# First batch of a four-layer conditional residual chain: LoRA products, last L2 downs, bias and mask steps in another order

**Trace summary.** How to read it: one execution, slowest core, us unless ns; L and a number is a source line. 1 busy time by engine, 2 the same in 40 slices (tenths; PEclk the granted TensorE clock), 3 DMA queues, 4 the chain that set the end, 5 groups by cost and what they waited for, 6 DMA issues and landing times.

```text
span 497.9 us, 6496 instructions
## 1 busy us (share of the span) xinstructions
PE 491.8 (99%) x2196; PEld 405.6 (81%) x2196; DVE 353.9 (71%) x573; ACT 174.7 (35%) x272; POOL 2.2 (0%) x8
## 2 busy tenths in 40 slices
PE   7999999999999999999999999999999999999997
PEld 6788887888888888888888888888888888888885
DVE  4887998568676878675768678765866764666664
ACT  5646232325342333234443323332434122333330
POOL 0010000000000000000000000000000000000000
PEclk9999999999999999999999999999999999999999
DMA  8833422221313102311323110313222200130001
GB/s 288 351 97 111 136 78 85 91 101 63 128 64 105 43 0 68 122 63 64 126 71 119 42 42 17 110 63 126 63 82 107 81 26 1 63 121 6 0 1 42
DMA packets 9953, 41.94 MB, mean 84 GB/s; under 512 B 1744, under 2 KB 1744, under 8 KB 9936
## 3 DMA queue, kind: packets, MB, share of 16 engines
q1 hardware_dynamic: 8208, 37.79, 21.8%
q10 hardware_dynamic: 1728, 3.93, 2.3%
HBM read 39.62 MB, written 2.10 MB: 84 GB/s over the span
## 4 chain that ended last, share of the span: by engine, by line
PE 95%; DVE 3%; DMA 1%; issue 1%; SPq 0%; DVEq 0%
PE act_ps L211 10%; PE act_ps L213 9%; PE lin_ps L211 9%; PE lin_ps L213 9%; PE act_ps L212 9%; PE lin_ps L212 9%; PE out_ps L213 8%; PE out_ps L211 8%; PE out_ps L212 8%; PE aux_ps L211 1%; PE aux_ps L213 1%; PE aux_ps L212 1%; DMA w_raw<-w_dram 1%; PE aux_ps L372 1%; PE aux_ps L381 1%; PE aux_ps L386 1%
## 5 line engine op out<-in xcount | busy, mean ns | idle before, releaser
L457 ACT ACTIVATE act_out<-act_ps 128x512 f32<-128x512 f32 x96 | 57.4, 598 | 254.7 <-PE act_ps L213 247.3
L513 DVE SCALAR_TENSOR_TENSOR hid_f<-act_out,cur_mix,lin_ps 128x512 f32<-128x512 f32 x64 | 47.9, 748 | 73.2 <-PE lin_ps L213 73.2
L526 DVE TENSOR_TENSOR hid_l<-hid_f,hid_h 128x512 fp32r<-128x512 f32 x112 | 77.6, 693 | 3.9
L432 DVE TENSOR_TENSOR ring_l<-raw,ring_h 128x768 fp32r<-128x768 f32 x80 | 76.1, 951 | 0.1
L426 ACT ACTIVATE ring_h<-raw 128x768 fp32r<-128x768 f32 x80 | 66.8, 838 | 0.0
L524 DVE CAST hid_h<-hid_f 128x512 fp32r<-128x512 f32 x112 | 47.9, 427 | 4.6
L211 PE MATMUL act_ps<-x_h,ring_h 128*128 128x512 f32 x128 | 50.7, 396 | 0.0
L213 PE MATMUL act_ps<-x_l,ring_h 128*128 128x512 f32 x128 | 49.9, 390 | 0.0
L211 PE MATMUL lin_ps<-x_h,ring_h 128*128 128x512 f32 x128 | 49.9, 390 | 0.0
L213 PE MATMUL out_ps<-hid_l,ring_h 128*128 128x512 f32 x128 | 49.8, 389 | 0.0
L212 PE MATMUL act_ps<-x_h,ring_l 128*128 128x512 f32 x128 | 49.8, 389 | 0.0
(11 more groups left out here) (180 smaller groups left out, 805.9 us busy)
## 6 DMA issues: line engine op xcount, KB each, us to landing
raw<-w_dram SPq DMA_DIRECT2D x44, 768.0 KB, 4.4
w_raw<-w_dram SPq DMA_DIRECT2D x4, 512.0 KB, 7.1
out_dram<-out_sb ACTq DMA_DIRECT2D x8, 256.0 KB, 2.0
x_f<-x_dram ACTq DMA_DIRECT2D x3, 512.0 KB, 4.1
x_f<-x_dram SPq DMA_DIRECT2D x2, 256.0 KB, 9.0
const_sb<-consts_dram SPq DMA_DIRECT2D x1, 258.0 KB, 6.8
out_sb<-consts_dram ACTq DMA_DIRECT2D x1, 256.0 KB, 2.8
const_sb<-consts_dram SPq DMA_DIRECT2D x1, 256.0 KB, 7.8
```

The source lines that it names most:

```text
L432: eng.tensor_tensor(l, src, h.bitcast(F32), ALU.subtract).then_inc(weight_split, 1)
L457: nc.scalar.activation(act_out[:, par, :], act_ps[par][:, :], ACT.Gelu_apprx_tanh).then_inc(act_done, 1)
L513: ins = nc.vector.scalar_tensor_tensor(out=hid_f[:, par, :], in0=act_out[:, par, :], scalar=cur_mix[:, e:e + 1], in1=lin_ps[par][:, :], op ...
L526: nc.vector.tensor_tensor(hid_l[:, buf, :], hid_f[:, par, :], hid_h[:, buf, :].bitcast(F32), ALU.subtract).then_inc(hid_split, 1)
```

**Starting point.**

| | before |
|---|---|
| median of 3 runs | 499.9 us (499.79 to 500.21) |
| the profiled execution's own time | 499.87 us |
| its span in the profile | 497.9 us |
| TensorE (PE) busy | 491.8 us, 99% |
| VectorE (DVE) busy | 353.9 us, 71% |
| ScalarE (ACT) busy | 174.7 us, 35% |
| granted TensorE clock, mean | 1.0 of full speed |
| chain that ended last | PE 95%, DVE 3%, DMA 1%, issue 1% |

**Task.**

```python
# x: (4, 512, 256); cond_8: (4, 8); experts E = 8
def L0(x, y, weight, mask, bias):                 # weight (8, 256, 256)
    w = einsum('bg,got->bot', y, weight * mask[None])
    return einsum('bnt,bot->bno', x, w) + bias
def L1(x, w, W_base, b_base, As, Bs):             # LoRA, rank 16, scaling 2.0
    h = einsum('btc,erc->bter', x, As)
    return einsum('btc,oc->bto', x, W_base) + b_base + 2.0 * einsum('bter,eor,be->bto', h, Bs, w)
def L2(x, onehot, W_up, b_up, W_gate, b_gate, W_down, b_down):   # hidden 512
    e = argmax(onehot)                            # one expert for each batch
    return (silu(x @ W_up[e].T + b_up[e]) * (x @ W_gate[e].T + b_gate[e])) @ W_down[e].T + b_down[e]
def L3(x, logits, ...):                           # hidden 1024
    w, sel = top2(softmax(logits)); w = w / w.sum()
    return sum(w[e] * mlp(x, e) for e in sel) + mlp(x, shared)   # mlp: gelu(x@gate) * (x@up) @ down
x = x + L0(x, cond_8, ...); x = x + L1(x, cond_8, ...)
x = x + L2(x, cond_8, ...); x = x + L3(x, cond_8, ...)
```

**Change tried.** All four batches' LoRA products are now made at the start, directly after one another, and ScalarE stores those of batches 1 to 3 there; batch 3 gets a bank of its own (`lin_ps[1]`), which the small product `b0_lora` then reuses. Nothing stands any more between the last down products of L2 and the first up products of L3. Those last down products (units 2 and 3) go through output half 0 for both units and then half 1, instead of unit by unit. The base part of the merged bias is made before its LoRA part, and the LoRA part moves behind the merged products. VectorE masks both halves of the mixed L0 weights before it makes the low part of x.

```diff
-        EFF_PS = (act_ps[0], out_ps[0], out_ps[1], out_ps[0])
+        EFF_PS = (act_ps[0], out_ps[0], out_ps[1], lin_ps[1])
@@ first_l2_ends
-            for d in range(U2 - LAG, U2):
-                pe.wait_ge(hid_split, d + 1)
-                w_h, w_l = unit_weights("layer2", d, d - U2)
-                for m in range(KD):
+            for m in range(KD):
+                for d in range(U2 - LAG, U2):
+                    if m == 0:
+                        pe.wait_ge(hid_split, d + 1)
+                    w_h, w_l = unit_weights("layer2", d, d - U2)
                     c = DOWN0 + m * P
                     last = product(pe, aux_ps[m][:, :], w_h[:, c:c + P], w_l[:, c:c + P],
                                    hid_h[:, d % HID, :], hid_l[:, d % HID, :], False, d == U2 - 1)
-                    if m == 0 and d == U2 - 1:
-                        last.then_inc(l2_half, 1)
-                last.then_inc(down_done, 1)
+                    if m == KD - 1:
+                        last.then_inc(down_done, 1)
+                if m == 0:
+                    last.then_inc(l2_half, 1)
@@ bias products
+        def bias_base_products(pe, ps):
+
+            pe.wait_ge(base_loaded, 16)
+            for m in range(KD):
+                for k in range(KD):
+                    nc.tensor.matmul(bias_cols(ps, m), base_sb[:, k * D + m * P:k * D + (m + 1) * P], bias0_cols(k),
+                                     start=m == 0 and k == 0, stop=False, skip_group_check=True)
+
         def bias_lora_products(pe, ps):
 
             pe.wait_ge(from_b0_done, 1)
             for m in range(KD):
                 nc.tensor.matmul(bias_cols(ps, m), lora_sb[:, C_B + m * P:C_B + (m + 1) * P], from_b0[:, :],
-                                 start=m == 0, stop=False, skip_group_check=True)
...
+                                 start=False, stop=m == KD - 1, skip_group_check=True).then_inc(bias_summed, 1)
@@ TensorE
             identity_products(pe, EFF_PS[0]).then_inc(w1_made, 1)
-            effective_products(pe, 1).then_inc(eff_done, 1)
+            for b in range(1, B):
+                effective_products(pe, b).then_inc(eff_done, 1)
...
             turn_mask(pe, MASK_PS)
-            b0_lora_products(pe, act_ps[1])
+            pe.wait_ge(w1_stored, B - 1)
+            b0_lora_products(pe, EFF_PS[B - 1])
             pe.wait_ge(w0_loaded[2], 16)
             for m in range(KD):
                 mix_group(5, m)
-            bias_lora_products(pe, act_ps[1])
             bias_base_products(pe, act_ps[1])
...
                 merged_products(pe, 0, m, PROD_PS[m], w1_f)
+            bias_lora_products(pe, act_ps[1])
             apply_products(pe, 0)
...
             first_l2_ends(pe)
-            pe.wait_ge(w1_stored, 1)
-            for b in range(2, B):
-                effective_products(pe, b).then_inc(eff_done, 1)
@@ ScalarE
-            store_w1(act, 1)
+            for b in range(1, B):
+                store_w1(act, b)
...
             layer2_out_high(act, 0)
-            for b in range(2, B):
-                store_w1(act, b)
@@ VectorE
-            nc.vector.tensor_tensor(from_b0[:, :], act_ps[1][:, 0:B], cond2[:, :], ALU.mult).then_inc(from_b0_done, 1)
+            nc.vector.tensor_tensor(from_b0[:, :], EFF_PS[B - 1][:, 0:B], cond2[:, :], ALU.mult).then_inc(from_b0_done, 1)
             first_w1(dve)
             w0_lead(dve, (6,))
-            mask_first(dve, 0)
+            for m in range(KD):
+                mask_first(dve, m)
             input_low(dve, 0, 0)
-            mask_first(dve, 1)
             dve.wait_ge(w1_ready, 1)
```

**Outcome.** About level: a run takes 0.15% less time than it did.

| | before | changed |
|---|---|---|
| median of 22 runs each | 499.88 us | 499.35 us (498.41 to 499.95) |
| ratio to before | | 0.9985, 95% interval 0.9979 to 0.9991 |
| the profiled execution's span | 497.9 us | 497.2 us |
| TensorE busy | 491.8 us | 492.0 us |

The ratio is a gain of about 0.75 us (0.0015 x 499.9), the medians differ by 0.53 us and the two profiled spans by 0.7 us. In this comparison the changed kernel is a little faster, by 0.1 to 0.2%.

A forecast was written before the change was run, and what follows sets the result against it. TensorE, busy 99% of the span, was taken to set the end, so savings in the first batch should reach it. 0.26 us at the start plus 0.55 at L2's end made 0.8 us: 499.1 us, range 498.5 to 499.7.

The forecast's parts named there:

- The products hid a chain: End of L2: with 1.5 us of LoRA products gone, the chain through VectorE and ScalarE limits; 0.55 us gained.
- The half-by-half order costs at the hidden split: Last L2 downs: the order needs the last hidden split before it is ready, so they end 0.2 to 0.3 us later.
- The start, 0.26 us: Start: mask steps come sooner, the weight sum moves from 15.56 to 15.30, 0.26 us gained, carried through the apply products.
- should just fit: Start: batches 2 and 3's products, about 1.7 us, move into TensorE's 1.80 us wait for group 3's weights.
- the rival that the prediction called a slower kernel of 500.4 us: Start: extra products overrun the wait and hold up ScalarE and the mixing, losing 1 us; 500.4 us, chance of slower 0.04.

The follow-up runs named there:

- the changed kernel a third time: The changed kernel unaltered, traced once more to see when the loads arrive; span 497.7 us, VectorE's step on the last load at 12.78 us.

**Why the prediction was right, and which size was off.**

The prediction was 499.1 us, faster by 0.8 us, in a range of 498.5 to 499.7; measured were 499.35 us and a ratio of 0.9985, or 0.75 us. The waits and the order of work that it named are the ones that the traces show. That the size came out as well is in part luck: one term was too small by 0.17 us, and the times hold less than the 0.93 us that the traces add up to. In a second comparison of the same two kernels the ratio was 0.9997 (0.9988 to 1.0006), no gain that can be told from none.

**The main cause.** At the end of the first batch's L2, 1.5 us of LoRA products for later batches left TensorE's queue, and 0.50 us of it came off the time (21.13 to 20.63 us from the first L2 up to L3's second unit). At the start, the new order of the bias and mask steps took 0.43 us off (7.49 to 7.06 us from the last L0 load to the first L2 up). Each part was also found by itself: with only the bias and mask steps reordered, the start took 7.06 us and the stretch at L2 stayed at 21.13; with the changed kernel's last down products put back unit by unit, so that only the LoRA products were gone from there, the stretch was 20.55 us. Together this is 0.93 us for loads that land at the same moment. In the two profiled executions the load came 0.22 us later in the changed one, which leaves 0.7 us, the difference of the spans. From L3's second unit on both kernels take the same 457.1 us.

**The products hid a chain, so only a third of them is gained: right.** The prediction had a chain of last down product, x update on VectorE, rounding on ScalarE and first shared up product behind the L2 products, and gave it 0.55 us of gain out of 1.5, read where the products of the second x half start. Counted from the first L2 up, they start 0.64 us earlier (18.68 us behind it for 19.32); 0.14 us of that is lost right behind, 0.11 of it in a slower first step after the stop, and 0.50 reaches L3's second unit. One further product of about 0.4 us put into the gap moved the end of the stretch by 0.01 us, so TensorE's queue no longer binds there.

**The half-by-half order costs at the hidden split: right, and the order brings nothing.** The prediction let the last down products end 0.2 to 0.3 us later for it. They did so by 0.34 us (the last one starts 16.78 us behind the first L2 up, for 16.44). With the old unit-by-unit order and nothing behind, the stretch was 20.55 us for 20.63, which repeats of the changed kernel, 0.06 us apart, hardly tell from equal. On the kernel before, the new order alone made it 0.33 us longer. The early first half is paid for by a stop for the last hidden split, and by a second stop for the second rounding.

**The start, 0.26 us: the term that was mis-sized.** The prediction took the first of the two weight sums (a half of the merged products plus base, LoRA and identity, added up on VectorE) to come 0.26 us sooner and carried that through. The start measured 0.43 us, and the bias and mask order alone, put on the kernel before, gave all 0.43. The step that failed was to stop the sum at the first of the two weight sums. That one gained 0.28 us (3.40 to 3.12 us behind the load), as said. The apply products end with the second, and that one had waited for the second merged product, which had waited for the second mask step; it gained 0.43 us (4.49 to 4.06). The 0.22 us of later loads hid this in the profiled run, where the first L2 up moved only from 19.65 to 19.44 us.

**The products "should just fit" into the 1.80 us wait: only where the loads come late.** That is TensorE's wait for the weights of group 3, the first that it mixes, and it is no fixed size. With only the bias and mask steps reordered, and these products not at the start, it was 0.40 us, the load being there at 7.1 us. With the products at the start TensorE got to group 3 at 8.13 us at the earliest, in the kernel with the down products unit by unit, 0.33 us after that load was there. From group 3 its queue needs 3.48 us to the mixing of the last load's group (11.11 to 14.59 us with the products made twice, no wait for a load between), so it is there at 11.61 us at the earliest, an estimate from these two traces. Loads that land before that moment give nothing more, while in the kernel before they do. This is the rival that the prediction called a slower kernel of 500.4 us and gave little chance. It is real, but takes gain back instead of turning it over. With the products made twice it stood open: mixing at 11.11 us for a load of 8.03 us, ratio 1.0012 (1.0003 to 1.0021). In the changed kernel itself no trace shows the last load's group held up; there the floor is read from the times. The fastest span of the changed kernel (496.5 us) was no shorter than the fastest of before (496.4), and 11.61 us and the distances behind it add up to 496.4. With the two batches' products left out a run of 495.7 us appeared.

**What stays open.** That floor is too low to explain all that is missing. Take the loads in the second comparison to have landed as the spans of before say (each less 485.7 us, the distance from the last load to the end): the mean span of the changed kernel would be 496.3 us without a floor and 496.6 with one at 11.61 us, an estimate; it was 497.1. With the products left out, 496.3 us was due and 496.6 came. In the first comparison only two of the 22 runs of before (499.07 and 499.25 us) are fast enough for such early loads, and yet the medians differ by 0.53 us where 0.93 was due. The first float32 products sometimes run slower, which puts TensorE at group 3 up to 1.0 us later (9.11 for 8.13 us); a floor that is at times at 12.6 us would, as an estimate (9.11 + 3.48 us), cover the rest. So would loads that land later on average in the changed kernel. No run tells the two apart, as only the profiled executions show when their loads landed.

TensorE's pace behind all this, one 512-column product every 0.23 us with 0.39 us from start to end, held in every kernel. The Trainium skill, TensorE: Matmul & The Clock Gate, section Single matmul latency, puts a single bf16 product at full clock at (398 + N)/2.4 ns, which is 379 ns for N = 512 as an estimate. The rows here have 0.39 us for products of another type, but the profile models where a product ends, so this is no test of the formula. Its section Back-to-back issue gap has N/2.4 + 2.5 ns for the isolated spacing at full clock, 216 ns as an estimate; starts in these traces are 0.227 us apart, and that decides here.

**What to carry to other kernels.**

Work that leaves the busiest engine's queue is worth only what stands out over the dependent chain it was hiding; count that chain through every engine, to the last of the halves that the next stage needs, and not to the first. A wait for a load is not free room of the length that one profile shows: if the load can land over a span of 2 us, work put ahead of it becomes a floor in the runs where it lands early. When loads move the start by more than the effect looked for, compare distances between events behind the load, not spans.

**What the runs showed of the hardware that was not expected.**

- The same loads, issued in the same order, let VectorE begin its last step anywhere from 10.86 to 12.78 us over nine executions of seven kernels, and within one kernel the spans follow one for one (12.38 and 497.2 us, 12.64 and 497.5, 12.78 and 497.7).
- TensorE's first float32 products ran at two paces. In the trace of before, batch 0's four took 379 to 483 ns each; in the two traces taken on one chip (the changed kernel a third time, and with the products twice) 587 to 794 ns. Views of those products, first before, then with the later products made twice (duration ns min/median/max):

```profile
L287 PE MATMUL act_ps<-x,out_sb x4: 379/379/483, 4.2 to 5.0; 128*128 128x256 f32 x4
```

```profile
L289 PE MATMUL act_ps<-x,out_sb x4: 634/634/794, 4.2 to 5.7; 128*128 128x256 f32 x4
```

  The granted clock is shown as 1.00 (2.4 GHz) in both, so the records do not name the reason; before them TensorE had worked since 0.83 us. It moves TensorE's start of the mixing by 0.9 us. The Trainium skill, TensorE: Matmul & The Clock Gate, section What's actually happening, has the number of slow first matmuls differ from run to run of the same kernel; the two paces here agree with that, their clock rows do not show it.
- After the stops at the end of L2, TensorE's first step to the next product took 0.33 or 0.34 us in place of 0.23, so each further stop there cost about 0.1 us beyond the wait.
